# GpSimd's indirect DMAs put in loops and groups, each group behind a small GpSimd instruction that takes the waits

## The chip, the cores and the metric

The program runs on one core of a Trainium2 chip. The core has five engines with an instruction stream each: PE (TensorE, matmul), DVE (VectorE), ACT (ScalarE), POOL (GpSimd) and SP (SyncE, which only issues DMAs here). They meet through semaphores. The metric is the device time of one execution in microseconds (us), as the median of the runs.

## The reference, cut to what matters

One layer of a graph network over 6250 nodes of 256 features with 100,000 edges: a normalised `xn`, a sum over edges (the part that this change touches most), a linear attention, and a mixture of experts with two of eight experts for each node.

```python
xn = layernorm(x)
gathered = edge_weight[:, None] * xn[dst]
agg = segment_sum(gathered, src, 6250)
gnn = agg @ W.T + b
q, k = elu(xn @ Wq.T) + 1, elu(xn @ Wk.T) + 1          # 8 heads of 32
mix = ((q @ (k.T @ v)) / max(q @ k.sum(), 1e-6)) @ Wproj.T + bproj
x = x + gnn + mix
h = layernorm(x)
scores, experts = top_k(h @ Wg.T + bg, 2)              # softmax over the two
x = x + sum(p_e * (relu(h @ W1[e].T + b1[e]) @ W2[e].T + b2[e]) for e in experts)
```

## The kernel before

The kernel runs five functions one after the other: `rank`, `collect`, `graph`, `route`, `experts`. Inside each, the five engines work at once, and only the semaphores named in the code order them. There is no scheduler: the order of each engine is the order of its block.

`rank` sorts the edges by their source block and, beside it, computes `z = xn @ W.T` for all nodes, in 28 turns (`NG`). In each turn ACT leaves the sorted records in `what[u]` (line 594, semaphore `s_what`), and GpSimd's `scatter` (line 369) writes them to DRAM with four indirect DMAs: 112 in all. Only the first of the four waits. ACT waits for a scatter's landing before it uses the same of the four buffers again. DVE runs long `tensor_tensor` instructions in each turn (lines 506, 514, 516).

`graph` is the longest stage. The edges stand in 902 tiles of 128. For each tile GpSimd's `gather` (line 961) fetches 128 rows of `z` (1 KB each) into one of `UG = 12` buffers `rows[k]`, with one indirect DMA. DVE compares (line 1067), ACT scales the result to the stationary matrices (line 985), PE multiplies (`product`, lines 1286 to 1288, three matmuls, semaphore `s_mm[k]` with the third), and DVE adds the product to the accumulator at a row read from memory (line 1206, semaphore `s_add[k]`). A turn `q` is twelve tiles. A gather into `rows[k]` of turn `q` waits for `s_mm[k] >= q`, that is for the product twelve tiles earlier; the first of a turn also waits for `s_idx`. Three PSUM banks (`BG = 3`) hold products, so PE waits for the add three tiles back. DVE prepares `LEAD = 6` tiles ahead, ACT holds `HG = 8`. PE, DVE and ACT run this stage in hardware loops of 24 tiles; GpSimd's part is written out, 902 gathers in a row. Between the tiles the same engines do the attention (`features`, then `attention`) and the splitting of the expert weights (`weights`), in three parts of the stage.

`experts` has 105 tiles. For each tile GpSimd gathers the token rows into `xs[u]` (line 1775) and scatters the result to the output with an adding DMA (line 1782). It runs `AHEAD = 6` gathers first and then alternates scatter `i` and gather `i + 6`, written out. A scatter waits for its `y` and for the landing of the scatter before. ACT waits for the landing of scatter `i - 2` before it writes the same `y` buffer. PE fills this stage with matmuls.

`Chain` is a helper that counts an engine's own instructions in a semaphore, so that one can wait for the ones before it (`sync`), also inside a loop (`enter`, `leave`). `paired` writes two steps, then a loop over pairs, then one step.

Of the kernel before, what the change touches and what calls it, by code (L numbers as in the profile page):

```python
# [6 lines left out]
ALU = mybir.AluOpType  # L7
# [16 lines left out]
ETM = (RUNS + NT * (RPT - 1)) // RPT  # L24
UG, HG, OG, BG, LEAD = 12, 8, 4, 3, 6
GAIN = 6
# [3 lines left out]
MT = (TOP * N + NE * (P - 1)) // P  # L30
# [30 lines left out]
def part_of(at, n):  # L61

    return slice(at, at + n) if isinstance(at, int) else bass.ds(at, n)
# [34 lines left out]
def build(nc, A, out):  # L98
    ctx = ExitStack()
    with ctx:  # L100
# [12 lines left out]
        c.column = k.take(P)  # L113
        c.idx = [k.take(UG, I32) for _ in range(2)]
        c.valid = k.take(1)
        c.column16 = k.take(P, F16)
# [53 lines left out]
def rank(nc, c, A):  # L170
# [106 lines left out]
    with nc.Block(no_gpsimd_drain=True) as block:  # L277
# [36 lines left out]
        def _(e):  # L314
# [28 lines left out]
            iota(kio, [[1, KR]])  # L343
            iota(kconst, [[0, NG], [P, KG]], by=1)
            e.wait_ge(s_end, 1)
            g.sync()
# [18 lines left out]
            def scatter(s):  # L365
                e.wait_ge(s_what, s.i + 1)
                for n in range(KG):
                    k = s.i * KG + n
                    e.indirect_dma_start(out=c.rec_d, out_offset=bass.IndirectOffsetOnAxis(ap=to[:, k:k + 1], axis=0),  # L369
                                         in_=what[s.u][:, n * RUN * PC:(n + 1) * RUN * PC],  # L370
                                         in_offset=None).then_inc(s_sc[s.u], 16)
# [6 lines left out]
        def _(e):  # L378
# [116 lines left out]
            e.wait_ge(s_wlo, 1)  # L495
            e.wait_ge(s_g, 15)
            v.link(e.tensor_copy(int1, place))
# [218 lines left out]
def paired(e, steps, body, chain=None, per=0):  # L716


    assert steps % 2
    body(Step(0, 0))  # L720
    body(Step(0, 1))
    with e.Fori(1, steps // 2) as j:
        if chain:
            chain.enter(j - 1, 2 * per)
        for u in range(2):
            body(Step(j, u))
    if chain:
        chain.leave(steps // 2 - 1)
    body(Step(steps // 2, 0, False))


def edges(c):


    return matrix(c.rec[:, 0:2 * ET].bitcast(F16), ET, 4)
# [54 lines left out]
def graph(nc, c, A):  # L790
# [57 lines left out]
    s_bmax, s_mt, s_mr, s_mb, s_scale, s_hi, s_lo = map(S, ("most", "most_t", "most_r", "most_b", "scale", "hi", "lo"))  # L848
    idx = c.idx
    first = lambda q: isinstance(q, int) and q == 0  # L850
# [33 lines left out]
    with nc.Block(no_gpsimd_drain=True) as block:  # L884
# [68 lines left out]

        def gather(e, q, u, tiles=UG):

            for k in range(tiles):
                if k == 0:
                    e.wait_ge(s_idx, q + 1)
                if not first(q):
                    e.wait_ge(s_mm[k], q)  # L960
                e.indirect_dma_start(out=rows[k], out_offset=None, in_=c.z_d,  # L961
                                     in_offset=bass.IndirectOffsetOnAxis(ap=idx[u][:, k:k + 1], axis=0)).then_inc(s_row[k], 16)

        @block.gpsimd
        def _(e):
            for q in range(turns - 1):
                gather(e, q, q % 2)
            gather(e, turns - 1, 1, tiles_of(LOOPS - 1) - UG)

# [692 lines left out]
def experts(nc, c, A):  # L1662
# [14 lines left out]
    S = lambda name: c.sem("experts_" + name)  # L1677
    s_b, s_bias, s_bx, s_tr, s_xt, s_h, s_relu, s_high, s_low, s_out, s_y2, s_y = map(S, (
        "b1", "bias", "b1_x", "tr", "xt", "h", "relu", "high", "low", "out", "y2", "y"))
    AHEAD = 6  # L1680
# [81 lines left out]
    with nc.Block(no_gpsimd_drain=True) as block:  # L1762
        @block.sync
        def _(e):
            e.dma_start(b1, A["b1T"]).then_inc(s_b, 16)
            e.dma_start(b2, A["b2"].rearrange("(a e) d -> a (e d)", a=1).to_broadcast([P, NE * D])).then_inc(s_b2, 16)
            e.wait_ge(s_b2, 16)

        @block.gpsimd
        def _(e):  # L1770
            def gather(s):
# [3 lines left out]
                e.indirect_dma_start(out=xs[s.u].bitcast(F32), out_offset=None, in_=c.tok_d,  # L1775
                                     in_offset=bass.IndirectOffsetOnAxis(ap=c.token[:, s.i:s.i + 1], axis=0)).then_inc(s_xs[s.u], 16)

            def scatter(s):
                e.wait_ge(s_y, s.i + 1)
                if not s.zero:  # L1780
                    e.wait_ge(s_ys[1 - s.u], 16 * (s.j + s.u))
                e.indirect_dma_start(out=c.out, out_offset=bass.IndirectOffsetOnAxis(ap=c.token[:, s.i:s.i + 1], axis=0),  # L1782
                                     in_=y[s.u], in_offset=None, compute_op=ALU.add,
                                     bounds_check=N - 1, oob_is_err=False).then_inc(s_ys[s.u], 16)
# [119 lines left out]
```

## Time and profile before

| | us |
|---|---|
| median of 3 runs | 2453.38 (2452.27 to 2455.70) |
| the profiled execution | 2453.38 |
| its span, first to last instruction | 2451.7 |
| POOL busy | 1409.0 (57%) |
| PE busy | 1685.1 (69%) |
| DVE busy | 1447.4 (59%) |
| ACT busy | 1306.2 (53%) |

The profile is of one execution. "Idle before" of a group of instructions is the time in which its engine did nothing just ahead of them; what stands behind the arrow is what ended it. "issue" means that the profile shows nothing that it waited for, and "remote" that a semaphore's update ended the wait and the profile can't tie it to an instruction that ended just then. Starts and ends of matmuls are modelled. In time order the stages are: `rank` to 307 us, `collect` to 326, `graph` to 1675, `route` to 1820, `experts` to the end.

### The profile page before, as it was taken

What the parts mean: (1) busy time and instruction counts of PE and PEld (TensorE: products, weight loads), DVE (VectorE), ACT (ScalarE), POOL (GpSimd) and SP (SyncE); (2) the same over time, 40 slices, a digit from 0 to 9 for tenths busy, and PEclk for the clock granted to TensorE, in tenths of its full rate; (3) what the DMA queues carried; (4) which work ended last, traced back from release to release, by engine and by line L of the source; (5) the groups of instructions that cost most, each with busy time, mean ns of one, the idle gap of its engine ahead of it and who ended that gap; (6) DMA issues with size and microseconds to landing.
All of it is one profiled execution on the core that took longest, in us unless ns stands there. A gap on an engine that the chain in (4) does not pass through costs nothing. (4 is left out here: it accounts for less than half of the span.)

```text
span 2451.7 us, 53365 instructions
## 1 busy us (share of the span) xinstructions
PE 1685.1 (69%) x13546; PEld 1215.1 (50%) x13546; DVE 1447.4 (59%) x3501; ACT 1306.2 (53%) x4202; POOL 1409.0 (57%) x1346
## 2 busy tenths in 40 slices
PE   6776446666666566666664444445379999999998
PEld 3465424444444455555542122213277777777776
DVE  7997535555555565555555555557755555555555
ACT  6454345555555455555555655655306666666665
POOL 3688846666666666666666666665354444444443
PEclk8998768888887787787886565655569999999999
DMA  4022144444444443333333334434302222222222
GB/s 144 18 84 70 54 137 131 131 132 131 129 129 129 132 116 100 100 101 99 100 90 90 91 107 122 151 115 142 109 29 45 47 47 45 47 47 48 46 47 31
DMA packets 140235, 224.43 MB, mean 92 GB/s; under 512 B 34055, under 2 KB 94673, under 8 KB 139955
## 3 DMA queue, kind: packets, MB, share of 16 engines
q0 software_dynamic: 67040, 146.22, 23.2%
q1 hardware_dynamic: 73042, 76.15, 10.2%
q8 instruction: 99, 1.62, 0.3%
q14 instruction: 54, 0.43, 0.1%
HBM read 181.40 MB, written 41.82 MB: 91 GB/s over the span
## 5 line engine op out<-in xcount | busy, mean ns | idle before, releaser
L961 POOL DMA_INDIRECT misc<-z_d,consts x902 | 858.1, 951 | 509.7 <-issue 252.3
L1206 DVE SCALAR_TENSOR_TENSOR acc<-ps,consts,acc 128x256 f32 x902 | 434.3, 482 | 535.7 <-remote 461.1
L1286 PE MATMUL ps<-misc 128*128 128x256 f16 x565 | 186.3, 330 | 309.3 <-DVE acc L1206 150.9
L985 ACT ACTIVATE rec<-rec,misc 128x128 f16<-128x128 f16 x674 | 228.8, 392 | 199.0 <-DVE rec L1067 124.8
L1742 ACT ACTIVATE misc<-ps,misc 128x128 f32<-128x128 f32 x840 | 240.1, 368 | 170.7 <-PE ps L1709 155.4
L1709 PE MATMUL ps<-misc,big 128*128 128x128 f16 x1680 | 327.4, 220 | 0.0
L1707 PE MATMUL ps<-misc,big 128*128 128x128 f16 x1680 | 327.1, 220 | 0.1
L1708 PE MATMUL ps<-misc,big 128*128 128x128 f16 x1680 | 326.9, 220 | 0.0
L1723 PE MATMUL ps<-big,rec 128*128 x840 | 320.2, 382 | 7.3 <-DVE rec L1843 4.9
L985 ACT ACTIVATE misc<-rec,misc 128x128 f16<-128x128 f16 x678 | 228.4, 391 | 145.3 <-DVE rec L1067 114.4
L1775 POOL DMA_INDIRECT misc<-tok_d,pos x105 | 103.8, 988 | 304.0 <-ACT misc L1813 240.5
L1286 PEld LDWEIGHTS ps<-misc 128*128 128x128 f16 x565 | 60.7, 107 | 413.1 <-issue 318.0
L1067 DVE TENSOR_SCALAR rec<-consts,misc 128x128 f16<-128x128 f16 x676 | 186.6, 276 | 59.5 <-issue 57.1
L1841 DVE CAST rec<-misc 128x512 f16<-128x512 f32 x210 | 89.8, 427 | 219.3 <-ACT misc L1742 212.5
L985 ACT ACTIVATE misc<-misc 128x128 f16<-128x128 f16 x452 | 155.9, 392 | 114.4 <-DVE misc L1067 91.9
L1286 PE MATMUL ps<-misc,rec 128*128 128x256 f16 x337 | 112.6, 334 | 141.8 <-issue 78.3
L1707 PEld LDWEIGHTS ps<-misc,big 128*128 x1680 | 164.8, 98 | 88.0 <-issue 1.2
L1782 POOL DMA_INDIRECT out<-misc,pos x105 | 170.5, 1624 | 53.4 <-issue 32.2
L1725 PE MATMUL ps<-big,rec 128*128 x735 | 200.4, 273 | 0.0
L1287 PE MATMUL ps<-misc 128*128 128x256 f16 x565 | 191.5, 339 | 0.0
L1288 PE MATMUL ps<-misc 128*128 128x256 f16 x565 | 191.0, 338 | 0.0
L369 POOL DMA_INDIRECT rec_d<-misc x112 | 155.0, 1384 | 50.1 <-issue 33.8
(335 smaller groups left out, 3884.0 us busy)
## 6 DMA issues: line engine op xcount, KB each, us to landing
big<-in_w2T SPq DMA_DIRECT2D x60, 256.0 KB
misc<-z_d,consts POOLq DMA_INDIRECT x902
big<-xT_d SPq DMA_DIRECT2D x98, 128.0 KB
big<-in_w1T SPq DMA_DIRECT2D x32, 256.0 KB
tok_d<-misc SPq DMA_DIRECT2D x50, 132.0 KB, 1.9
xT_d<-misc SPq DMA_DIRECT2D x49, 128.0 KB
z_d<-misc SPq DMA_DIRECT2D x49, 128.0 KB
acc<-in_x SPq DMA_DIRECT2D x1, 6144.0 KB
```

The costliest lines, as they stand in the source:

```text
L961: e.indirect_dma_start(out=rows[k], out_offset=None, in_=c.z_d, in_offset=bass.IndirectOffsetOnAxis(ap=idx[u][:, k:k + 1], axis=0)).then_i ...
L985: e.activation(hot[t % HG][:, half, :], same[t % OG], ACT.Copy, scale=near[t // UG][:, t % UG, 1 + half:2 + half]).then_inc(s_hot, 1)
L1206: e.scalar_tensor_tensor(out=rows_of, in0=out_ps[t % BG], scalar=c.gain, in1=rows_of, op0=ALU.mult, op1=ALU.add).then_inc(s_add[k], 1)
L1286: e.matmul(o, w[:, 0, :], rows[k][:, 0:D], start=True, stop=False)
L1287: e.matmul(o, w[:, 0, :], rows[k][:, D:2 * D], start=False, stop=False)
L1288: e.matmul(o, w[:, 1, :], rows[k][:, 0:D], start=False, stop=True).then_inc(s_mm[k], 1)
L1707: e.matmul(o, w1h[:, at], xT[s.u][:, h, :], start=h == 0, stop=False)
L1708: e.matmul(o, w1h[:, at], xT[s.u][:, DH + h, :], start=False, stop=False)
L1709: l = e.matmul(o, w1l[:, at], xT[s.u][:, h, :], start=False, stop=h == DH - 1)
L1723: l = e.matmul(y_ps[s.u], high[s.u][:, m, :], c.w2[:, bass.ds(at, 2 * D)], start=m == 0, stop=m == HB - 1)
L1725: e.matmul(y_ps[s.u][:, 0:D], low[s.u][:, m, :], c.w2[:, bass.ds(at, D)], start=False, stop=False)
L1742: l = e.activation(hidden[:, m, :], h_ps[s.u][:, m, :], ACT.Relu, bias=b1x[s.u][:, m:m + 1])
```

## The change

A new function `carry` waits for GpSimd's own last counted instruction and then adds two pairs of numbers in a spare tile of eight columns, `c.spare`, which nobody reads. It stands ahead of indirect DMAs, behind their `wait_ge` lines, so that the waits belong to it and the DMAs behind it wait for nothing themselves.

In `rank` it stands ahead of each turn's four scatters; `c.spare` is cleared there, for which DVE's wait for GpSimd's count goes from 15 to 16. In `graph` the gathers go in groups of `QG = 6`: one wait for the last of the six products of the turn before, one `carry`, six DMAs; and the turns stand in a hardware loop of two turns. In `experts` each gather and scatter first copies its column of indices into a tile of its own (`at`, `to`), then `carry`, then the DMA, and the middle 99 of the 105 steps are in a loop; a scatter also waits for the landing of the scatter two before.

```diff
+UG, HG, OG, QG, BG, LEAD = 12, 8, 4, 6, 3, 6
...
+        c.spare = k.take(8)
...
+            g.add(e.memset(c.spare, 0.0))
...
             def scatter(s):
                 e.wait_ge(s_what, s.i + 1)
+                carry(e, g, c.spare)
                 for n in range(KG):
...
-            e.wait_ge(s_g, 15)
+            e.wait_ge(s_g, 16)
...
+def carry(e, g, spare):
+
+
+    g.sync()
+    g.add(e.tensor_tensor(spare[:, 4:6], spare[:, 0:2], spare[:, 2:4], ALU.add))
...
-        def gather(e, q, u, tiles=UG):
+        def gather(e, g, q, u, tiles=UG):
 
             for k in range(tiles):
-                if k == 0:
-                    e.wait_ge(s_idx, q + 1)
-                if not first(q):
-                    e.wait_ge(s_mm[k], q)
+                if k % QG == 0:
+                    if k == 0:
+                        e.wait_ge(s_idx, q + 1)
+                    if not first(q):
+                        e.wait_ge(s_mm[k + QG - 1], q)
+                    carry(e, g, spare)
                 e.indirect_dma_start(out=rows[k], out_offset=None, in_=c.z_d,
...
-            for q in range(turns - 1):
-                gather(e, q, q % 2)
-            gather(e, turns - 1, 1, tiles_of(LOOPS - 1) - UG)
+            g = Chain(e, s_g)
+            gather(e, g, 0, 0)
+            gather(e, g, 1, 1)
+            with e.Fori(1, LOOPS - 1) as j:
+                g.enter(j - 1, 2 * UG // QG)
+                for u in range(2):
+                    gather(e, g, j * 2 + u, u)
+            g.leave(LOOPS - 2)
+            gather(e, g, turns - 2, 0)
+            gather(e, g, turns - 1, 1, tiles_of(LOOPS - 1) - UG)
...
             def gather(s):
                 if not s.fresh:
                     e.wait_ge(s_tr, s.i - 1)
                     e.wait_ge(s_p, s.i - 1)
+                g.add(e.tensor_copy(at[s.u], c.token[:, part_of(s.i, 1)]))
+                carry(e, g, c.spare)
...
             def scatter(s):
                 e.wait_ge(s_y, s.i + 1)
+                if not s.fresh:
+                    e.wait_ge(s_ys[s.u], 16 * s.j)
                 if not s.zero:
                     e.wait_ge(s_ys[1 - s.u], 16 * (s.j + s.u))
+                g.add(e.tensor_copy(to[s.u], c.token[:, bass.ds(s.i, 1)]))
+                carry(e, g, c.spare)
...
+            def both(s):
+                scatter(s)
+                gather(s.later(AHEAD))
             for i in range(AHEAD):
                 gather(Step(i // 2, i % 2))
-            for i in range(MT):
+            paired(e, MT - AHEAD, both, g, 4)
+            for i in range(MT - AHEAD, MT):
                 scatter(Step(i // 2, i % 2))
-                if i + AHEAD < MT:
-                    gather(Step((i + AHEAD) // 2, i % 2))
```

GpSimd's order in `graph` before, from the last of the first turn's gathers on. A row is an instruction of the program; the names of semaphores are those under which their numbers were first used, in `rank`: `rank_load` is here `s_idx`, and `rank_vector`, `rank_consts`, `rank_cast`, `rank_hot`, `rank_counts` are `s_mm[0]` to `s_mm[4]`.

```order
L961 DMA misc<-z_d,consts 128x512 x11
L961 DMA misc<-z_d,consts 128x512 [waits rank_vector,rank_load]
L961 DMA misc<-z_d,consts 128x512 [waits rank_consts]
L961 DMA misc<-z_d,consts 128x512 [waits rank_cast]
L961 DMA misc<-z_d,consts 128x512 [waits rank_hot]
L961 DMA misc<-z_d,consts 128x512 [waits rank_counts]
```

The same place in the changed kernel, with the loop that replaces the rest. `rank_x` is here GpSimd's own count, `rank_runs` is `s_mm[5]`, `rank_diff` is `s_mm[11]`.

```order
L973 DMA misc<-z_d,consts 128x512 x6
L981 UNCONDITIONAL_BRANCH
L981 ISA
L91 ISA [waits rank_runs,rank_load]
L739 TENSOR_TENSOR consts<-consts 128x2 [waits rank_x]
L973 DMA misc<-z_d,consts 128x512 x6
L91 REGISTER_ALU [waits rank_diff]
L739 TENSOR_TENSOR consts<-consts 128x2 [waits rank_x]
L973 DMA misc<-z_d,consts 128x512 x6
```

Twelve waits of a turn have become two, none of them on a DMA, and in the loop they stand on instructions of the sequencer ahead of the small addition.

GpSimd's order in `rank` where the scatters begin, before:

```order
L369 DMA rec_d<-misc 28928x32 [waits rank_to,rank_what,rank_blank,rank_gpsimd]
L369 DMA rec_d<-misc 28928x32 x3
L369 DMA rec_d<-misc 28928x32 [waits rank_what]
L369 DMA rec_d<-misc 28928x32 x3
L369 DMA rec_d<-misc 28928x32 [waits rank_what]
```

And in the changed kernel:

```order
L739 TENSOR_TENSOR consts<-consts 128x2 [waits rank_what,rank_to,rank_gpsimd,rank_blank]
L372 DMA rec_d<-misc 28928x32 x4
L739 TENSOR_TENSOR consts<-consts 128x2 [waits rank_gpsimd,rank_what]
L372 DMA rec_d<-misc 28928x32 x4
L739 TENSOR_TENSOR consts<-consts 128x2 [waits rank_gpsimd,rank_what]
```

One instruction more for each turn, 28 in all, and the waits have moved to it.

GpSimd's order in the changed `experts`, one scatter and one gather in the loop:

```order
L1807 ISA [waits experts_ystore1,experts_y]
L1808 ISA [waits experts_ystore0]
L1808 COPY misc<-pos 128x1
L91 REGISTER_ALU
L739 TENSOR_TENSOR consts<-consts 128x2 [waits experts_gpsimd]
L1810 DMA out<-misc 6250x256
L1797 ISA [waits experts_shares,experts_tr]
L1797 COPY misc<-pos 128x1
L91 REGISTER_ALU
L739 TENSOR_TENSOR consts<-consts 128x2 [waits experts_gpsimd]
L1799 DMA misc<-tok_d,misc 128x264
```

Each of the 210 DMAs has got two small instructions ahead of it.

## Rows read from the trace of the kernel before

**Rows 1.** Windows of three stages; columns: us, busy of PE, PEld, DVE, ACT, POOL (count), granted clock, DMA share, GB/s.

```profile
118.00:307.00 189.00, 120.79 (x1033) 101.40 (x1031) 147.62 (x126) 87.72 (x190) 154.84 (x112) 0.87 0.23 71
326.00:1675.00 1349.00, 782.09 (x4160) 521.70 (x4161) 745.73 (x2280) 721.93 (x2306) 858.12 (x902) 0.76 0.40 117
1823.00:2452.00 629.00, 607.87 (x7140) 473.11 (x7140) 332.65 (x630) 379.62 (x1366) 274.25 (x210) 0.99 0.27 47
```

**Rows 2.** The page's costliest groups: shapes, count | busy us, mean ns | idle before and releasers.

```profile
L961 POOL DMA_INDIRECT misc<-z_d,consts x902 | 858.1, 951 | 509.7 <-issue 252.3 <-remote 228.0 <-PE ps L1288 27.4
L1206 DVE SCALAR_TENSOR_TENSOR acc<-ps,consts,acc 128x256 f32 x902 | 434.3, 482 | 535.7 <-remote 461.1
...
L1775 POOL DMA_INDIRECT misc<-tok_d,pos x105 | 103.8, 988 | 304.0 <-ACT misc L1813 240.5
...
L1782 POOL DMA_INDIRECT out<-misc,pos x105 | 170.5, 1624 | 53.4 <-issue 32.2
```

**Rows 3.** The gathers by source line: first and last start, then what ended the idle time.

```profile
L961 POOL DMA_INDIRECT misc<-z_d,consts x902: 942/949/1422, 326.2 to 1673.6; - x181
...
  remote: 228.0, 140
```

**Rows 4.** Windows of the gathers alone: two stretches of the graph stage, count in brackets.

```profile
500.00:600.00 100.00, 62.54 (x67) 0.84 0.44 130
1400.00:1500.00 100.00, 64.67 (x69) 0.62 0.34 100
```

**Rows 5.** Timeline of POOL, 604 to 625 us: start, duration, instruction, idle before.

```profile
604.17 0.95 POOL L961 DMA_INDIRECT misc<-z_d,consts  x1 [0.30 <-issue]
606.91 0.95 POOL L961 DMA_INDIRECT misc<-z_d,consts  x1 [1.78 <-remote]
...
614.76 0.94 POOL L961 DMA_INDIRECT misc<-z_d,consts  x1 [1.90 <-remote]
...
625.02 0.95 POOL L961 DMA_INDIRECT misc<-z_d,consts  x1 [1.79 <-remote]
```

**Rows 6.** Timeline of all engines, 599 to 607 us, around one pause.

```profile
600.24 0.27 PE L1288 MATMUL ps<-misc,rec 128*128 128x256 f16 x1
...
606.62 0.39 ACT L992 ACTIVATE big<-ps 128x256 f32<-128x256 f32 x1 [2.75 <-remote]
606.84 0.48 DVE L1206 SCALAR_TENSOR_TENSOR acc<-ps,consts,acc 128x256 f32 x1 [3.69 <-remote]
```

**Rows 7.** Timeline of all engines, 336 to 347 us: the first pause.

```profile
336.29 0.48 DVE L1206 SCALAR_TENSOR_TENSOR acc<-ps,consts,acc 128x256 f32 x1 [1.51 <-issue]
...
336.49 0.27 PE L1288 MATMUL ps<-misc 128*128 128x256 f16 x1
...
343.85 0.95 POOL L961 DMA_INDIRECT misc<-z_d,consts  x1 [0.31 <-issue]
346.84 0.48 DVE L1206 SCALAR_TENSOR_TENSOR acc<-ps,consts,acc 128x256 f32 x1 [9.90 <-remote]
346.91 0.95 POOL L961 DMA_INDIRECT misc<-z_d,consts  x1 [2.10 <-remote]
```

**Rows 8.** The scatters of rank by source line: duration ns min/median/max, first and last start.

```profile
L369 POOL DMA_INDIRECT rec_d<-misc x112: 957/965/2565, 117.9 to 305.7; - x112
```

**Rows 9.** DVE by line and shape, 118 to 307 us.

```profile
L516 DVE TENSOR_TENSOR big<-big 128x1792 int32<-128x1792 int32 x27 | 54.4, 2016 | 0.0
```

**Rows 10.** POOL by line and shape: its smallest instruction that reads a tile.

```profile
L318 POOL TENSOR_SCALAR_AFFINE_SELECT big<-big 128x2 f32<-128x2 f32 x1 | 0.2, 178 | 0.0
```

**Rows 11.** Timeline of POOL, the first gathers of experts and its last scatters.

```profile
1823.03 0.98 POOL L1775 DMA_INDIRECT misc<-tok_d,pos  x1 [4.57 <-POOLq L1593]
...
2433.87 1.56 POOL L1782 DMA_INDIRECT out<-misc,pos  x1 [3.00 <-DMA out<-misc,pos]
...
2448.54 1.56 POOL L1782 DMA_INDIRECT out<-misc,pos  x1 [2.26 <-ACT misc L1750]
```

More of the change, by code:

```diff
@@ L24 @@
 ETM = (RUNS + NT * (RPT - 1)) // RPT
-UG, HG, OG, BG, LEAD = 12, 8, 4, 3, 6
+UG, HG, OG, QG, BG, LEAD = 12, 8, 4, 6, 3, 6
 GAIN = 6
@@ L848, in graph @@
     s_bmax, s_mt, s_mr, s_mb, s_scale, s_hi, s_lo = map(S, ("most", "most_t", "most_r", "most_b", "scale", "hi", "lo"))
-    idx = c.idx
+    idx, spare = c.idx, c.spare
     first = lambda q: isinstance(q, int) and q == 0
@@ L1677, in experts @@
     S = lambda name: c.sem("experts_" + name)
-    s_b, s_bias, s_bx, s_tr, s_xt, s_h, s_relu, s_high, s_low, s_out, s_y2, s_y = map(S, (
-        "b1", "bias", "b1_x", "tr", "xt", "h", "relu", "high", "low", "out", "y2", "y"))
+    s_b, s_bias, s_bx, s_tr, s_xt, s_h, s_relu, s_high, s_low, s_out, s_y2, s_y, s_g = map(S, (
+        "b1", "bias", "b1_x", "tr", "xt", "h", "relu", "high", "low", "out", "y2", "y", "gpsimd"))
+    at, to = ([misc.take(1, I32) for _ in range(2)] for _ in range(2))
     AHEAD = 6
@@ L1770, in _ @@
         def _(e):
+            g = Chain(e, s_g)
             def gather(s):
@@ L1774, in gather @@
                     e.wait_ge(s_p, s.i - 1)
+                g.add(e.tensor_copy(at[s.u], c.token[:, part_of(s.i, 1)]))
+                carry(e, g, c.spare)
                 e.indirect_dma_start(out=xs[s.u].bitcast(F32), out_offset=None, in_=c.tok_d,
-                                     in_offset=bass.IndirectOffsetOnAxis(ap=c.token[:, s.i:s.i + 1], axis=0)).then_inc(s_xs[s.u], 16)
+                                     in_offset=bass.IndirectOffsetOnAxis(ap=at[s.u][:, 0:1], axis=0)).then_inc(s_xs[s.u], 16)
             def scatter(s):
                 e.wait_ge(s_y, s.i + 1)
+                if not s.fresh:
+                    e.wait_ge(s_ys[s.u], 16 * s.j)
                 if not s.zero:
                     e.wait_ge(s_ys[1 - s.u], 16 * (s.j + s.u))
-                e.indirect_dma_start(out=c.out, out_offset=bass.IndirectOffsetOnAxis(ap=c.token[:, s.i:s.i + 1], axis=0),
+                g.add(e.tensor_copy(to[s.u], c.token[:, bass.ds(s.i, 1)]))
+                carry(e, g, c.spare)
+                e.indirect_dma_start(out=c.out, out_offset=bass.IndirectOffsetOnAxis(ap=to[s.u][:, 0:1], axis=0),
                                      in_=y[s.u], in_offset=None, compute_op=ALU.add,
                                      bounds_check=N - 1, oob_is_err=False).then_inc(s_ys[s.u], 16)
+            def both(s):
+                scatter(s)
+                gather(s.later(AHEAD))
             for i in range(AHEAD):
                 gather(Step(i // 2, i % 2))
-            for i in range(MT):
+            paired(e, MT - AHEAD, both, g, 4)
+            for i in range(MT - AHEAD, MT):
                 scatter(Step(i // 2, i % 2))
-                if i + AHEAD < MT:
-                    gather(Step((i + AHEAD) // 2, i % 2))
             e.wait_ge(s_ys[0], 16 * (MT // 2 + 1))
```

## The prediction

> **What bounds the kernel now.** I read three windows first, one for each stage in which the change acts [rows 1]. In `rank` POOL is busy 154.84 of 189 us, more than any other engine. In `graph` no engine is near full: POOL 858.12 of 1349 us, PE 782.09, DVE 745.73, ACT 721.93. In `experts` PE is busy 607.87 of 629 us, so GpSimd's work there has PE to hide behind.
>
> `graph` is the stage to understand. The groups of the page give its idle time [rows 2]. GpSimd's 902 gathers last 951 ns each. Of the 509.7 us idle before them, 252.3 are "issue" and 228.0 "remote". DVE's add sits idle 535.7 us, 461.1 of it "remote". By line there are 140 "remote" waits of GpSimd, 228.0 / 140 = 1.63 us each [rows 3]. The timeline shows the shape [rows 5]. From 606.91 to 614.76 - 1.90 = 612.86 GpSimd issues five gathers (k = 7 to 11 of the turn), each 1.25 us after the last (0.95 us and 0.30 us between them), then it pauses 1.90 us. From 614.76 to 625.02 - 1.79 = 623.23 it issues seven, and pauses 1.79 us. So twelve tiles take 625.02 - 606.91 = 18.11 us, 1.51 us each, where twelve gathers at GpSimd's own pace would take 12 x 1.252 = 15.0. The pace is hardly different later in the stage, although what runs between the tiles differs: 67 gathers in 100 us at 500 us, 69 at 1400 us [rows 4].
>
> What is the pause a wait for? The gather at 606.91 (k = 7) waits for the product twelve tiles earlier. PE's record of that product's third matmul starts at 600.24 and lasts 0.27 us [rows 6]. Yet DVE, which waits for the same product, starts its add at 606.84, after 3.69 us idle. ACT, which waits for an earlier matmul, starts at 606.62. Three engines go on within 0.3 us of each other, six microseconds after PE's records. So what comes late is not the multiplication, but what PE's semaphores tell the others. It comes about 1.5 us after GpSimd's last gather of the burst (604.17 + 0.95 = 605.12). The first pause of the stage shows it in the large [rows 7]: the add at 336.29 is in time; the next product is recorded at 336.49, the gathers run on without a break to 344.80, and the add that waits for it starts at 346.84, after 9.90 us of idle time. GpSimd's first twelve gathers wait for no product; the three after them do, and PE's news stays away while such instructions stand behind a running DMA.
>
> My reading: PE's updates are held back while GpSimd has a long row of indirect DMAs that carry their own waits, and they pass once GpSimd has come to the waiting one. The trace can't prove the mechanism. It proves that the pause isn't compute, and that GpSimd's own pace is the next bound below it.
>
> **The change part by part.** I add on the profiled execution's own 2453.38 us, with a span of 2451.7 and 1.7 us around it; this is also the median of the three runs.
>
> *Graph, waits.* The stage goes from the first gather at 326.2 to the last at 1673.6, 1347.4 us [rows 3]. If the pauses go, GpSimd's pace is what is left: 902 x (0.951 + 0.30) = 1128 us, with 0.951 from [rows 2] and 0.30 the gap between gathers [rows 5]. Gathers wait for the last of six products instead of each for its own. At that moment the six tiles of the other half are landed or under way, and GpSimd needs 6 x 1.25 = 7.5 us for the next group. PE, DVE and ACT need 782 / 902, 746 / 902 and 722 / 902 us for a tile, at most 0.87 [rows 1], so 5.2 us for six. The wait is met before GpSimd comes to it, if PE's news isn't late. Queued behind the new wait are six gathers, and behind those PE's next six products; that is what a late product would now cost.
>
> *Graph, carry.* 902 tiles in sixes are 151 additions of 128x2. No such row exists. From below: GpSimd's smallest instruction that reads a tile took 0.178 us [rows 10]. From above: that, a further gap of 0.30 us between it and the DMA and again as much for the wait on the addition before and the registers of the loop, and a DVE instruction of 0.48 us that may be in its way: 1.26 us. I take 0.5 us, near the lower end because nothing is queued that it must wait for: 151 x 0.5 = 76 us (27 to 190). Graph: 1128 + 76 - 1347 = -143 us (-192 to -29).
>
> *Rank.* The scatters start at 117.9 and 305.7 us; 112 of them with 0.30 us between fill this stretch (112 x (1.384 + 0.30) = 189 us, with the mean from 154.84 / 112 = 1.383), so GpSimd is what the stage's end waits for, and 28 additions lie on the path [rows 1, 8]. At 0.5 us that is +14 us (28 x 0.178 = 5 from below). The scatters themselves show a dearer case: their median is 0.965 us and their longest 2.565, beside DVE's instructions of 2.02 us, 27 of them in one line alone [rows 8, 9]. If each addition had to wait for one of these in full, it would be 28 x (2.02 + 0.48) = 70 us. I keep 14, and 70 as the upper end.
>
> The Trainium skill, "SBUF — State Buffer", section "SBUF: two separate sides", speaks against the change here: a DVE instruction with two SBUF inputs contends with a GpSimd instruction that reads SBUF, not with one that only writes it, and whichever comes second waits. The addition reads, and lines 506, 514 and 516 have two SBUF inputs. By the rule the additions meet such an instruction more often than not. The stretched scatters agree with a shared port, though the rule as put would spare a pure writer. By it the term would be nearer 28 us than 14.
>
> *Experts.* Two small instructions ahead of each of 210 DMAs, 0.36 us from below and some 1.5 us from above. For a tile GpSimd works 0.99 + 1.62 us and idles before gathers 304.0 / 105 = 2.9 us [rows 2]; a tile takes 629 / 105 = 6.0 us [rows 1]. The chain of scatters, each waiting for the landing of the one before, is 1.56 + 3.00 us [rows 11], with 0.7 to 1.5 us added at most 6.1 us. It stays about inside PE's 6.0. The scatter's new wait asks for what the wait beside it already implies. Only the first gather and the last scatter have no cover: +2 us in all (+1 to +10, where the chain would show). The memset that raises DVE's wait to 16 takes no time that anyone waits for: GpSimd then stands still until DVE's `s_end`.
>
> Sum: 2453.4 - 143 + 14 + 2 = 2326 us.
>
> **The rivals.**
>
> *Slower: the news stays late, and now six tiles wait for it.* The mechanism is the pause itself, if it comes from the DMAs running and not from their waits. For it: the pauses end 1.5 to 1.9 us after a burst's last gather whatever the tile, and a burst of six DMAs without waits is a burst too. Against it: at the start of the stage a product became visible at 336.29 during a row of gathers without such waits [rows 7]. A group would cost 6 x 1.252 + 1.8 + 0.5 = 9.8 us, or 1.64 us for a tile: 902 x 1.64 = 1479 us, +132. If every second group starts without a pause, (12 x 1.252 + 1.8 + 1.0) / 12 = 1.49 us, +0. In between, +66, with rank and experts: 2453 + 66 + 16 = 2535 us. It decides as soon as the pause per group stays above 18.11 / 2 - 7.51 - 0.5 = 1.04 us. Chance 0.26.
>
> *The pace is kept by something else.* 67 and 69 gathers in 100 us under different work look like a rate of their own, 1.49 us each, which pauses only space out. Then graph stays at 1347 us, the additions hide in the pauses, and rank and experts are added: 2453 + 16 = 2469 us, or 2455 if the additions in rank are hidden too. Against it: GpSimd does gather at 1.25 us for seven and more in a row, and their landings release PE each time. Chance 0.14.
>
> *Half of the gain.* The pauses shrink but stay, once in twelve tiles: 75 x 1.8 = 135 us come back, or the additions cost their upper 1.26 us. 2326 + 75 to 115 = 2400 to 2440 us. Chance 0.14.
>
> **How the numbers follow.** Forecast 0.46, the rivals 0.26, 0.14 and 0.14. The forecast's own range is 2280 to 2395 (ends of graph's and rank's terms, not all at once). For 8 in 10 I need both sides: from 2285 to 2540, which leaves out the low tail and the worst of the slower rival. A change of 0.2%, 5 us, is about what a measurement of this kernel can tell from none. Faster by more: 0.46 + 0.14 = 0.60. Within it: 0.05, from the kept pace and the overlap of the rivals. Slower: 0.35.
>
> **What would show it.** In the changed profile the gathers' line should have almost no "remote" idle time and DVE's add less than 100 us of it, with the gathers' first and last start about 1200 us apart. The small addition should show 151 + 28 + 210 = 389 times, with a mean below 0.5 us. In rank the last scatter should start 10 to 20 us later. PE should stay at 97% in experts. If "remote" stays above 150 us on GpSimd or moves to the addition, the reading of the waits is wrong. If pauses of 1.5 us or more stand before most of the additions, the slower rival holds.

## The result: 3.8% slower, and the profile after

| | before | after |
|---|---|---|
| median of 4 runs, us | 2453.11 | 2546.78 |
| lowest and highest, us | 2452.27 to 2455.7 | 2544.98 to 2550.22 |
| span of the profiled execution, us | 2451.7 | 2544.5 |
| ratio after / before | | 1.0379, 95% interval 1.0358 to 1.0398 |

The forecast was 2326 us. The time lies 7 us above the upper end of the range that went with it, 2285 to 2540 us, and 12 us from the 2535 us of its slower rival.

The windows of the changed kernel answer to [rows 1] (columns as there; rank, graph, experts):

```profile
118.00:322.00 204.00, 125.15 (x1033) 105.07 (x1031) 147.84 (x126) 87.29 (x190) 173.47 (x139) 0.83 0.21 65
340.00:1784.00 1444.00, 775.60 (x4185) 514.01 (x4185) 757.23 (x2301) 721.80 (x2316) 890.71 (x1053) 0.74 0.38 109
1922.00:2544.00 622.00, 603.61 (x7151) 475.49 (x7149) 347.50 (x634) 378.85 (x1366) 396.42 (x630) 0.99 0.28 47
```

In graph the work of PE, DVE and ACT is what it was, and the stage is longer: idle time was added, not work. In experts PE is busy 603.61 of 622 us, 97%. By source line (first and last start, then what ended the idle time), the first piece the gathers, the second the scatters of rank, the third the small addition, the fourth the scatters of experts:

```profile
L973 POOL DMA_INDIRECT misc<-z_d,consts x902: 942/946/1477, 340.4 to 1780.2; - x181
...
L372 POOL DMA_INDIRECT rec_d<-misc x112: 954/983/2792, 118.0 to 321.1; - x112
...
L739 POOL TENSOR_TENSOR consts<-consts x389: 188/194/1870, 117.2 to 2540.7; 128x2 f32<-128x2 f32 x195
its engine sat idle before it (us, times) until:
  PE ps L1307: 154.8, 45
  remote: 99.1, 64
...
L1810 POOL DMA_INDIRECT out<-misc x105: 1568/1609/1975, 1949.2 to 2541.4; - x105
```

| stretch | before, us | after, us | difference |
|---|---|---|---|
| rank, first to last scatter | 305.7 - 117.9 = 187.8 | 321.1 - 118.0 = 203.1 | +15.3 |
| last scatter of rank to first gather of graph | 326.2 - 305.7 = 20.5 | 340.4 - 321.1 = 19.3 | -1.2 |
| graph, first to last gather | 1347.4 | 1439.8 | +92.4 |
| last gather of graph to first scatter of experts | 1844.0 - 1673.6 = 170.4 | 1949.2 - 1780.2 = 169.0 | -1.4 |
| experts, first to last scatter | 2448.5 - 1844.0 = 604.5 | 2541.4 - 1949.2 = 592.2 | -12.3 |

The groups of the page stand against [rows 2]:

```profile
L973 POOL DMA_INDIRECT misc<-z_d,consts x902 | 860.5, 954 | 287.7 <-issue 285.2
L1225 DVE SCALAR_TENSOR_TENSOR acc<-ps,consts,acc 128x256 f32 x902 | 435.0, 482 | 603.7 <-remote 512.4
L739 POOL TENSOR_TENSOR consts<-consts 128x2 f32<-128x2 f32 x389 | 110.5, 284 | 313.8 <-PE ps L1307 154.8
```

The gathers wait for nothing any more. The wait has moved to the addition ahead of them, and it has grown: 99.1 us "remote" and 154.8 us in which PE had really not done the product yet (45 times, 3.4 us each), where before had 228.0 and 27.4. DVE's "remote" went from 461.1 to 512.4 us. The timeline of POOL shows two groups:

```profile
639.98 0.19 POOL L739 TENSOR_TENSOR consts<-consts 128x2 f32<-128x2 f32 x1 [3.60 <-PE ps L1307]
640.64 0.96 POOL L973 DMA_INDIRECT misc<-z_d,consts  x1 [0.47 <-issue]
...
646.92 0.95 POOL L973 DMA_INDIRECT misc<-z_d,consts  x1 [0.30 <-issue]
649.50 0.19 POOL L739 TENSOR_TENSOR consts<-consts 128x2 f32<-128x2 f32 x1 [1.63 <-remote]
650.16 0.96 POOL L973 DMA_INDIRECT misc<-z_d,consts  x1 [0.47 <-issue]
```

None of these six gathers carries a wait, and the pause behind them is there all the same: 650.16 - 647.87 = 2.29 us from the last gather's end to the next gather. Counted over the traces, gaps of more than 0.6 us between two gathers in a row (in the changed kernel the addition and the 0.47 us behind it are in them):

```
kernel       gaps   sum us   mean us   rows of gathers between them
before        165    263.1      1.59   1 to 15 long, 5 (49 times) and 7 (29 times) most often
after         115    338.3      2.94   6 (80 times), 12 (35 times)
```

There are fewer pauses, and they are nearly twice as long. That is the loss. The experiments ask what makes them long, and what they are.

### The profile page after: what moved, and what is told of

Read it like the earlier page. It is cut to its first block and busy times, and to the rows that moved or that the text cites. A ratio compares the mean times of both kernels' runs of the same rounds, so it can differ in the third digit from the quotient of the medians.

```text
span 2544.5 us, 55005 instructions
## 1 busy us (share of the span) xinstructions
PE 1667.6 (66%) x13546; PEld 1204.8 (47%) x13546; DVE 1469.4 (58%) x3501; ACT 1301.8 (51%) x4202; POOL 1582.8 (62%) x1946
## 5 line engine op out<-in xcount | busy, mean ns | idle before, releaser
L1225 DVE SCALAR_TENSOR_TENSOR acc<-ps,consts,acc 128x256 f32 x902 | 435.0, 482 | 603.7 <-remote 512.4
L739 POOL TENSOR_TENSOR consts<-consts 128x2 f32<-128x2 f32 x389 | 110.5, 284 | 313.8 <-PE ps L1307 154.8
L1871 DVE CAST rec<-misc 128x512 f16<-128x512 f32 x210 | 109.9, 523 | 222.5 <-ACT misc L1762 191.9
L1086 DVE TENSOR_SCALAR rec<-consts,misc 128x128 f16<-128x128 f16 x676 | 176.0, 261 | 60.4 <-issue 55.4
L1810 POOL DMA_INDIRECT out<-misc x105 | 172.1, 1639 | 43.0 <-issue 41.5
L372 POOL DMA_INDIRECT rec_d<-misc x112 | 156.1, 1393 | 30.5 <-issue 26.7
```

The costliest lines, as they stand in the source:

```text
L1225: e.scalar_tensor_tensor(out=rows_of, in0=out_ps[t % BG], scalar=c.gain, in1=rows_of, op0=ALU.mult, op1=ALU.add).then_inc(s_add[k], 1)
```

## The experiments

All ratios are to the kernel before, timed beside each run on the same chip. Beside eight of the runs that kernel took 2471 to 2472 us, beside the others 2451 to 2454. The eight are `experts_only`, `rank_alone`, `experts_waits_stay`, `graph_only`, `group_waits`, `carry_alone`, `tile_additions` and `small_loads`. The first three leave graph as it was, and their gathers still span 1360.5, 1363.1 and 1365.1 us, where the trace of before has 1347.4. So in graph the traces of the eight are compared with these three.

### The change taken apart

**graph_only**: only the edits of graph.

> The kernel before with the change of graph alone. The gathers' first and last start were 1439.8 us apart in the changed kernel and 1347.4 before, so 2453 + 92 = 2545 us if the parts simply add; rank's share is then 2547 - 2545 - (experts alone - 2453), about +14 us.

Measured: 1.0374 (1.0349 to 1.0400). Graph's part alone is as large as the whole loss.

**rank_alone**: only the 28 additions of rank.

> The kernel before with the change of rank alone: 28 additions ahead of the groups of four scatters. By the changed trace, in which the last scatter starts 15.4 us later, + 12 to + 16 us, ratio 1.005 to 1.007; by the dear case of a shared port (2.5 us for each) + 70 us, 1.028.

Measured: 1.0057 (1.0040 to 1.0074), 14 us of 2472. In the changed kernel's rank an addition is dearer than in any other stage, 648 ns in the mean. The idle time before the scatters hardly pays for it: it is 30.5 us, where before had 33.8 besides the wait for ACT ahead of the first scatter.

```profile
L372 POOL DMA_INDIRECT rec_d<-misc x112 | 156.1, 1393 | 30.5 <-issue 26.7 <-POOL consts L739 3.8
L739 POOL TENSOR_TENSOR consts<-consts 128x2 f32<-128x2 f32 x27 | 17.5, 648 | 0.6
```

**experts_only**: only the edits of experts.

> The kernel before with the change of experts alone (private copies of the offsets, the addition ahead of every DMA, the loop). Between the first and the last scatter of experts the changed kernel took 592.2 us where before took 604.5. If this gain belongs to experts' own edit, this kernel takes 2453 - 12 = 2441 us; if it came from what graph left behind (another clock, another start), it takes 2453 to 2456 us.

Measured: 0.9954 (0.9936 to 0.9972). The gain is experts' own. The product 1.0374 x 1.0057 x 0.9954 = 1.0385 is the changed kernel's ratio within its interval: the parts add.

### What in graph costs: the group or the addition

**group_waits**: the grouping alone, with no addition and no loop.

```diff
-                if not first(q):
-                    e.wait_ge(s_mm[k], q)
+                if not first(q) and k % 6 == 0:
+                    e.wait_ge(s_mm[k + 5], q)
```

> The kernel before with one edit: in graph the wait for the product stands at every sixth gather only and asks for the last product of the six, on the DMA itself, without an addition and without a loop. Theory A, coupling (one late product holds six gathers): the pauses grow, 1.64 us for a tile as in the slower rival without the addition's 0.5, so + 60 to + 100 us, 2510 to 2550. Theory B, the addition's price: the pauses stay in sum what they were (218 us before, 196 after), and only the addition cost time, so 2430 to 2456 us here.

Measured: 1.0290 (1.0263 to 1.0318). Theory A. Its gathers, by line (busy, mean ns, idle and releasers):

```profile
L961 POOL DMA_INDIRECT misc<-z_d,consts x902 | 858.2, 951 | 600.1 <-issue 258.7 <-PE ps L1288 205.7 <-remote 135.8
```

The same picture as in the changed kernel: "remote" falls, and a true wait for PE takes its place (54 times, 205.7 us, 3.8 us each). 124 pauses of 2.78 us stand here, 344 us in all, where the three traces with graph as it was have 166 to 177 pauses and 280 to 286 us.

**carry_alone**: the 151 additions of graph alone; each gather keeps its own wait.

```diff
             for k in range(tiles):
+                if k % 6 == 0:
+                    carry(e, g, spare)
```

> The kernel before with one edit: an addition of 128x2 ahead of every sixth gather of graph, 151 in all, which waits for the addition before it; the waits for the products stay where they were, on every gather. Theory A, coupling: the additions lie in pauses that are there anyway, so 2455 to 2490 us. Theory B, the addition's price (0.19 us, a gap of 0.47 us behind it and 0.40 ahead of it where 0.30 stood, 0.76 us): 151 x 0.76 = 115 us, or 92 as in the changed kernel, so 2540 to 2570 us.

Measured: 0.9996 (0.9979 to 1.0014). Theory B is out: 151 additions cost nothing that can be measured, the lower end of what theory A allowed. The timeline of POOL shows why. Where GpSimd needn't wait, the addition sits in the gap between two gathers:

```profile
619.97 0.94 POOL L972 DMA_INDIRECT misc<-z_d,consts  x1 [0.30 <-issue]
620.92 0.21 POOL L738 TENSOR_TENSOR consts<-consts 128x2 f32<-128x2 f32 x1
621.29 0.97 POOL L972 DMA_INDIRECT misc<-z_d,consts  x1 [0.15 <-issue]
624.02 0.95 POOL L972 DMA_INDIRECT misc<-z_d,consts  x1 [1.76 <-remote]
```

From end to start it is 621.29 - 620.91 = 0.38 us instead of 0.30: 0.08 us for an addition. Where GpSimd waits, the addition is over before the wait ends. It costs more only when it carries the wait itself, as in the changed kernel: then 0.19 + 0.47 us follow the news. Graph_only is above group_waits by 1.0374 - 1.0290 = 0.8 points, about 20 us, of which the two traces show 6.6 (gathers over 1444.7 and 1438.1 us); the addition behind the wait and the loop share it, and were not told apart.

**changed_tile_waits**: the changed kernel, where each gather has its own wait back, written out without the loop; additions, rank and experts stay as changed.

> The changed kernel with one part taken back: in graph every gather waits for its own product again (twelve tiles back, written out without the loop); the addition ahead of every sixth gather, and the changes of rank and experts, stay. If the grouping is the loss, the ratio to before is 1.0057 (rank alone) x 0.9954 (experts alone) x 0.9996 (the additions in graph alone) = 1.001, 0.998 to 1.004; if something else in the changed kernel costs, over 1.010.

Measured: 1.0006 (0.9991 to 1.0021). With the grouping and the loop gone from the changed kernel, its loss is gone.

**groups_of_3**: as group_waits, with three for six.

> The kernel before with one edit: groups of three gathers, the first of which waits for the last product of its three. With six, 124 pauses of 2.78 us stood in graph (344 us), with a wait for each tile 165 of 1.59 (263 us). Theory A2: a pause ends 1.5 us after the row of DMAs plus the time that PE needs to report the rest of the group, so 2 tiles of about 0.5 us instead of 5: between the two, +20 to +45 us, ratio 1.008 to 1.018. A loss as with six (over 1.025) or none (below 1.003) would say that it does not grow with the group.

Measured: 1.0078 (1.0050 to 1.0105), just below the 1.008 to 1.018 that was expected: 148 pauses of 1.86 us. One, three, six tiles to a group: 1.59, 1.86, 2.78 us for a pause.

**ring9** and **ring6**: each gather keeps its own wait, but for the product nine, or six, tiles back.

```diff
-                if not first(q):
-                    e.wait_ge(s_mm[k], q)
+                if not first(q) or k >= 9:
+                    e.wait_ge(s_mm[(k + 3) % UG], q + (k + 3) // UG)
```

> The kernel before with one edit: every gather of graph waits for the product nine tiles earlier instead of twelve, still each for its own. In group_waits the six gathers asked for products 7 to 12 tiles earlier, 9.5 in the mean, and graph lost 2.9% of the kernel. Theory A1, a group is no more than a shallower ring: nine tiles cost the same, +2.5 to +3.3%. Theory A2, the loss comes from handing over six at a time: with a wait for each tile three tiles less cost little, 0 to +1%.

> The kernel before with one edit: every gather of graph waits for the product six tiles earlier, still each for its own. This is as strict as the first gather of each group in group_waits, and stricter than the others. Theory A2 (the loss is in handing over six at a time, and the length of the ring matters little because shorter rows of DMAs hold PE's news back for less time): ratio 0.990 to 1.010. Theory A1' (what hurt group_waits is that its first gather asks for a product only seven tiles back): at least the 1.029 of group_waits.

Measured: 0.9966 (0.9952 to 0.9980) and 0.9979 (0.9963 to 0.9995). Theory A2 holds, and ring9 is even below its range, which began at no change. Ring6 is at every gather at least as strict as group_waits, and is 3% faster than it, even a little faster than before. So what costs isn't how early a product is asked for; it is that one wait holds six gathers. With a wait for each tile, GpSimd starts again on the first piece of news, and PE does the further products while it gathers. With the group it stands until PE has worked off and reported the last of six.

### What the pauses are

**more_banks**: 4 and 6 PSUM banks for the products in two of graph's three parts, so that PE can run further ahead of DVE.

```diff
-    out_ps = [c.bank[k][:, 0:D] for k in range(BG)]
+    def out_of(at, t):
+        k = (0, 1, 2, 7)[t % 4] if at < B0 else t % 3 if at < L0 else t % 6
+        return c.bank[k][:, 0:D]
+
+    def depth(at, t):
+        return 4 if at < B0 else 3 if at < L0 or at == L0 and t < 6 else 6
```

> The kernel before with one edit: in graph the products go to 4 PSUM banks while features run and to 6 in the last part (from turn 27), instead of 3; attention keeps 3. Theory C: TensorE's late news closes a circle through these banks (PE waits for DVE's addition three tiles back, DVE for PE's news), so that more banks let PE work on and the pauses shrink in both parts: 20 to 80 us less (ratio 0.97 to 0.99). Theory D: the news is late whatever PE does, and the pauses, which wait for the ring of twelve rows, stay: within 0.3%.

Measured: 0.9990 (0.9977 to 1.0003). Theory D: DVE's "remote" fell to 408.0 us, the pauses of GpSimd didn't (162, 266 us).

**half_rows**: gathers of half the bytes.

> The kernel before, where each gather of graph fetches half of each row (512 of 1024 bytes, the same number of rows and instructions; the sums are of half rows, and 12 fills at the start cost 3 to 10 us). Theory F, the transfers keep the news back: the pauses shrink by a third or more, 70 us or more off, ratio 0.97 or less. Theory E, GpSimd's work on the instruction keeps it back: the pauses stay, ratio 0.995 to 1.01.

Measured: 1.0000 (0.9984 to 1.0016). The bytes don't matter: theory F is out as far as it rests on them.

**plain_loads**: plain loads in the place of all gathers.

```diff
-                e.indirect_dma_start(out=rows[k], out_offset=None, in_=c.z_d,
-                                     in_offset=bass.IndirectOffsetOnAxis(ap=idx[u][:, k:k + 1], axis=0)).then_inc(s_row[k], 16)
+                e.dma_start(rows[k], c.z_d[k * P:k * P + P, :]).then_inc(s_row[k], 16)
```

> The kernel before, where each gather of graph is a plain load of the same number of bytes by the same queue of GpSimd (12 fixed blocks of the table, so the sums are those of other rows; waits and landings are unchanged). Theory E: GpSimd's work on an indirect DMA (0.95 us each) is what keeps PE's news back. Then PE's news is on time, DVE's add has little remote idle time, and graph takes what its busiest engine needs, 0.87 us a tile, 785 to 950 us instead of 1347, so the kernel 1890 to 2060 us by the scale of 2453. Theory F: the landing transfers keep it back, whoever issues them; then remote idle time of over 200 us stays on DVE's add.

Measured: 1933.0 us, 0.7878. The page's lines of gathers (now plain) and additions:

```profile
L961 POOL DMA_DIRECT2D misc<-z_d x902 | 480.7, 537 | 363.5 <-PE ps L1287 216.5
L1205 DVE SCALAR_TENSOR_TENSOR acc<-ps,consts,acc 128x256 f32 x902 | 434.2, 481 | 28.6 <-PE ps L1287 9.9
```

DVE's idle time before its additions is 28.6 us, where [rows 2] has 535.7. The same bytes, queue, waits and number of landings: theory E. The packets are the same, too: between 500 and 700 us GpSimd's queue moved 6357 packets for 133 indirect gathers in the kernel before and 10033 for 210 plain loads here, 48 for each in both, and 17.36 and 27.41 MB, 2.7 KB a packet. The profile's semaphore events agree: with plain loads each of the 902 updates of `s_mm` stands 0.01 us behind the record of its matmul. As the times of matmuls are modelled, "late news" in the kernel before means late against the record; whether the update is late or the matmul itself ends late, the traces can't tell. The window of this stage shows what a stage without late news looks like, PE's granted clock (0.93, where [rows 1] has 0.76) included:

```profile
330.00:1150.00 820.00, 636.61 (x4148) 447.87 (x4147) 729.74 (x2272) 694.80 (x2296) 476.67 (x895) 0.93 0.63 191
```

**alternating**: every second gather a plain load.

> The kernel before, where every second gather of graph is a plain load of the same bytes by the same queue (the sums are those of other rows). Theory M: an indirect DMA holds PE's news back only in a row of its kind, so that a plain load in between lets it through: DVE's add shows under 150 us of remote idle time and graph takes GpSimd's pace or DVE's, 451 x (0.95 + 0.54 + 0.4) = 852 us, ratio 0.80. Theory N: each indirect DMA holds it back by itself, for its 0.95 us and some 1.5 us after it: the news is late still, 250 us or more of remote idle time, graph halfway between 824 and 1347 us, 1050 to 1120 us, ratio 0.88 to 0.91.

Measured: 1969.0 us, 0.8025. Theory M, on its number. The page and the timeline of POOL:

```profile
L964 POOL DMA_INDIRECT misc<-z_d,consts x451 | 443.9, 984 | 157.2 <-issue 149.0
L1209 DVE SCALAR_TENSOR_TENSOR acc<-ps,consts,acc 128x256 f32 x902 | 433.8, 481 | 59.7 <-PE ps L1291 35.4
```
```profile
600.72 0.97 POOL L964 DMA_INDIRECT misc<-z_d,consts  x1 [0.30 <-issue]
601.69 0.59 POOL L962 DMA_DIRECT2D misc<-z_d  x1
602.58 0.98 POOL L964 DMA_INDIRECT misc<-z_d,consts  x1 [0.30 <-issue]
```

451 gathers still run, 602.58 - 600.72 = 1.86 us apart, and none of DVE's idle time is "remote". It is a row of gathers that holds the news back, or how densely they come; each gather by itself doesn't.

**tile_additions**: an addition, which carries the wait, ahead of each of the 902 gathers.

> The kernel before with an addition of 128x2 ahead of every gather of graph (902), which carries the gather's own wait for its product twelve tiles back; no groups. An addition that needn't wait costs 0.08 us between two DMAs (0.02 + 0.21 + 0.15 where 0.30 stood), one that waits some 0.47 more. Theory I: a row of DMAs with nothing between them holds PE's news back, and a compute instruction in the row lets it through, as it seems to in experts: the pauses (263 us) go, graph takes 902 x 1.33 = 1200 us, ratio 0.93 to 0.96. Theory J: in graph it is the share of time in which GpSimd works on DMAs that counts, whatever stands between: the pauses stay and the additions are paid for or hidden, ratio 0.998 to 1.035.

Measured: 1.0076 (1.0059 to 1.0093). Theory J by its number, although the pauses shrank by a quarter: 144 pauses and 208 us of them remain, where `rank_alone` and `experts_waits_stay`, timed beside it, have 166 and 177 pauses, 280 and 286 us. The additions cost 902 x 0.08 = 72 us and somewhat more, as the gathers last 977 ns each instead of 951, and so the gathers span 1378.5 us where those two have 1363.1 and 1365.1. A compute instruction in the row does not do what a plain load does.

**small_loads**: a plain load of 16 bytes after every third gather, with the change of experts.

```diff
+                if k % 3 == 2:
+                    n = q * (UG // 3) + k // 3
+                    if n:
+                        e.wait_ge(s_g, 16 * n)
+                    e.dma_start(spare[0:1, 0:4], c.xT_d[0:1, 0:4]).then_inc(s_g, 16)
```

> The kernel before with the change of experts (ratio 0.9954 by itself) and, in graph, a plain load of 16 bytes by GpSimd's queue after every third gather (300 in all), which waits for the landing of the one before; all gathers and their waits unchanged. Theory M (a plain load breaks the row and lets PE's news through): the pauses of 263 us go or shrink below 60, GpSimd's pace with the loads (0.2 to 0.6 us each) is 902 x 1.252 + 300 x 0.4 = 1250 us, 1190 to 1310 with the ends, ratio with experts 0.935 to 0.985. Theory O (the row is broken only where fewer indirect DMAs are issued in a given time): the pauses stay and the small loads are hidden or paid for, ratio 0.995 to 1.05.

Measured: 0.9948 (0.9934 to 0.9961), where experts alone gives 0.9954; the gathers span 1365.7 us, hardly more than the 1360.5 to 1365.1 without the loads. Its page:

```profile
L970 POOL DMA_INDIRECT misc<-z_d,consts x902 | 877.4, 973 | 336.4 <-issue 262.9
L1220 DVE SCALAR_TENSOR_TENSOR acc<-ps,consts,acc 128x256 f32 x902 | 435.5, 483 | 539.7 <-remote 388.2
L976 POOL DMA_DIRECT2D consts<-xT_d x300 | 167.7, 559 | 4.9 <-issue 2.9
```

Neither theory holds as put. GpSimd's idle time that isn't "issue" fell from 509.7 - 252.3 = 257 to 336.4 - 262.9 = 73.5 us, as theory M says, and the 300 loads took 167.7 us, as theory O says: 16 bytes cost GpSimd as much as 128 KB (559 and 537 ns). DVE's news is still late, 388.2 us in sum.

### Experts, and a version that beats both

**experts_additions** and **experts_waits_stay**: the additions alone, ahead of experts' gathers and scatters, without copies, loop or new wait. In the first the waits come to stand on the additions, in the second they stay on the DMAs.

> The kernel before, where experts' gathers and scatters each have the addition of 128x2 ahead of them, but no private copies of the offsets, no loop and no further wait. Experts alone gained 0.46%. Theory G: the gain comes from the spacing between gather and scatter (0.30 us before, 1.0 to 1.5 us with copy and addition), which lets PE's news through; an addition alone leaves 0.38 us between two DMAs, so little or nothing is gained, 0.998 to 1.001. Theory H: the gain comes from moving the waits from the DMAs to the addition; then it is here in full, 0.994 to 0.997.

> As experts_additions (ratio 0.9956), but each addition stands ahead of the waits, which stay on the DMAs. Theory I (a compute instruction between DMAs lets the news through): the gain stays, 0.994 to 0.997. Theory K (a DMA that is queued with its wait unfulfilled keeps PE's news back, and the addition takes the wait off it): the gain goes, 0.999 to 1.002, and the mean lag of L1709's news in experts is back near 2.1 us.

Measured: 0.9956 (0.9940 to 0.9971) and 0.9962 (0.9950 to 0.9975). Theories G and K are out, and so is the cause that theory H names: neither the wider spacing by the copies nor the place of the wait is needed for the gain, the 210 additions are enough. How they give it is not settled. The traces show where the time goes. Between the first scatter and the last, the times from each record of the hidden layer's third matmul (L1709 before) to PE's next matmul sum to 118.5 us before and 106.5 in `experts_only`; behind PE's other lines the sums differ by less than 1 us each. The next matmul is there L1723, which waits for what DVE makes in line 1843 out of ACT's result, for which ACT had waited for the news of an earlier L1709. Of the 210 updates of L1709, 50 came over 0.5 us after the record before (up to 1.3 us), 36 in experts_additions, 43 in experts_waits_stay and none in `experts_only`. The 2.1 us in the mean that the expectation names does not come out of the trace: matched with the next update, the mean is 0.26 us. Some news is late in experts too, but the additions alone gain nearly all and make little of it earlier.

**ring9_experts**: the change of experts, and graph as in ring9.

> The version that the runs so far point to: the kernel before with the change of experts and, in graph, a wait for each tile on the product nine tiles back; no additions in rank or graph. If the two gains add, 0.9954 x 0.9966 = 0.992, 20 us less than before; if graph's gain was chance, 0.9954.

Measured: 0.9928 (0.9902 to 0.9955), 18 us less than before. That is what two gains that add would give, but the interval just includes the 0.9954 of experts alone, so the adding is likely and not shown.

## Why the prediction was wrong, point by point

*What bounds graph.* The reading of the pauses held: they aren't compute, PE's news is late, and it comes 1.5 to 1.9 us after a row of gathers. Without indirect DMAs the news is on time (no "remote" on DVE's addition in `plain_loads`), and graph then takes 824.5 us.

*Graph, waits: the step that failed.* "PE's updates are held back while GpSimd has a long row of indirect DMAs that carry their own waits." The waits have nothing to do with it: in the changed kernel no gather carries one, and DVE's "remote" rose to 512.4 us. From this came the next sentence, that the wait for the sixth product "is met before GpSimd comes to it, if PE's news isn't late". The condition was named and not priced in the sum. The evidence for it was thin: one product at the start of the stage had become visible in a row of gathers without waits [rows 7]. One early event was weighed against a shape that repeats itself 140 times [rows 3]. The term was -219 us (1128 for 1347); it came to about +70 to +90.

*The slower rival* had the mechanism ("if it comes from the DMAs running and not from their waits") and its point of decision: a pause per group above 1.04 us. Measured on the addition, over graph's stretch (busy, mean ns, idle before):

```profile
L739 POOL TENSOR_TENSOR consts<-consts 128x2 f32<-128x2 f32 x151 | 30.2, 200 | 280.8 <-PE ps L1307 154.8 <-remote 99.1 <-ACT consts L994 18.0
```

280.8 / 151 = 1.86 us of idle time for a group, for which it took 1.8. It then put its +66 midway between a pause at every group (+132) and at every second (0); 115 of 150 changes of group have one, and it came to +92. Rank and experts, with the stretches between them, gave 93 - 92 = +1 us instead of its +16. An error of 26 us below and one of 15 above leave the 12 us between its sum and the result: that it came so close is in part luck.

*The kept pace* (a rate of its own) is refuted: graph takes 0.91 us a tile in `plain_loads`, and grouping the waits moved the time by 2.9%. *Half of the gain* fell with the first step.

*Graph, carry*: +76 us forecast from 0.5 us each. Measured: nothing in `carry_alone`, and at most the 0.8 points between two other kernels. The lower bound from [rows 10], 27 us, was already too dear: an instruction put into a gap that was there cost 0.08 us, not its own duration.

*Rank*: +14 us forecast, +15.3 in the trace, 14 by the ratio. The size was right, the parts less so: the 27 additions in the window last 648 ns each and 17.5 us in all, where 178 ns was the lower bound for one and 0.5 us the guess with its gaps. In graph's stretch the addition lasts 200 ns (30.2 us for 151). In rank 18 of the 27 last 0.20 to 0.21 us and nine last 1.13 to 1.87 us. Each of the nine starts inside one of DVE's instructions of 2.02 us (lines 517 and 519, before 514 and 516) and ends 0.05 us after it, as here:

```profile
181.07 2.03 DVE L517 TENSOR_TENSOR big<-big,misc 128x3584 f16<-128x3584 f16 x1
181.27 1.87 POOL L739 TENSOR_TENSOR consts<-consts 128x2 f32<-128x2 f32 x1
```

By the Trainium skill, "SBUF — State Buffer", section "SBUF: two separate sides", a DVE instruction with two SBUF inputs and a GpSimd instruction that reads SBUF can't run at once: the one that starts second waits for the whole of the first. The trace agrees: the two instructions shown end at 183.10 and 183.14 us. What was wrong is how often they would meet, "more often than not": it was nine of 27, 12 us of waiting in all, and so the term was 14 to 15 us and not near 28.

*Experts*: +2 us forecast, -12.3 measured, also as a ratio (0.9954). PE at 97% held and was read as cover that nothing could improve. But PE stood 12 us longer behind L1709 before than with the change, and 50 of the 210 updates of that line were late there, which the change ended. The late news seen in graph should have been looked for in the other stage with indirect DMAs.

*What would show it.* The bound given for a wrong reading (over 150 us of "remote", or a move to the addition) was met: 99.1 us "remote" and 154.8 of PE stand on the addition. So was, in substance, the sign of the slower rival: 109 of the additions wait for PE's news (45 and 64 times), 2.3 us each.

## What to carry to other kernels

Before several waits are joined into one, look at how the waits end today: if they end with the first piece of late news, the joined wait ends with the last, and everything behind it starts together. An instruction placed in a gap between two DMAs may cost nothing, and a DMA may delay engines that have no share in it; both are seen only from a kernel that takes the one thing away. Where a term rests on "if the news isn't late", that condition is the forecast and needs the price of its failure beside it.

## What the runs showed of the hardware

- A row of GpSimd's indirect DMAs delays what TensorE's semaphores tell DVE, ACT and GpSimd: DVE's addition starts 2.73 us after the record of its product's last matmul in the mean before, 3.00 after the change, 1.25 with plain loads and 0.98 where gathers and plain loads alternate. It does not depend on the bytes (half of them: 2.74 us), nor on the waits that the DMAs carry. By what means one acts on the other is open; the runs name only what does and what doesn't change it.
- Plain loads on the same queue in the place of every second gather end it (DVE's "remote" 0). Whether it takes the load between two gathers or only the lower number of gathers is open. An addition between two gathers changes it little (pauses down by a quarter), and a load of 16 bytes after every third gather only in part (DVE's "remote" 388.2 us).
- An indirect gather of 128 rows takes 0.95 us of GpSimd and 0.30 us of gap, whether the row has 1024 or 512 bytes; a plain load 0.54 to 0.59 us for 128 KB and 0.56 for 16 bytes, with no gap ahead of it behind a gather.
- GpSimd's addition of 128x2 takes 0.20 us, and up to 1.87 us when it starts inside one of DVE's instructions of 2.02 us: it then ends 0.05 us after that one.
